# Register loads of the merge-path loops: 32 words for 16 steps on TensorE, gate counts of four turns and ends of eight groups in one load each

## The chip, the cores and the metric

The kernel runs on one core of a Trainium2 chip. The metric is the device time of one execution in microseconds (us), as the median of several runs. A traced execution is longer by some microseconds than the others.

## The reference

Four graph layers, each with a pre-normalisation and a residual, over 50000 nodes of 128 channels and 50000 edges (`src` random, `dst` sorted and denser at low numbers):

```python
h = relu(layernorm(x)); x = x + attention_over_edges(h, edge_index, edge_weight)   # 8 heads, softmax over all edges, out.at[row].add(msgs)
h = relu(layernorm(x)); x = x + gat(h, src, dst)                                   # 4 heads, softmax over the edges of one dst, segment_sum by dst
h = relu(layernorm(x)); x = x + mlp(concat(h, mean of edge_attr by src, u))        # three linear layers with batch norm
h = relu(layernorm(x)); x = x + linear(concat(h, mean of h[dst] by src))           # out[row] = sum of x[col] / degree
```

What matters here are the sums over edges by `src` or by `dst` (`segment_sum`, `.at[].add`) and the reads of a node's row for each of its edges: both walk the edges in sorted order beside the nodes in order.

## The kernel before

Edges are sorted on the chip, twice (by source and by target). 128 sorted edges make an edge tile (391 of them, 392 slots), 128 nodes a node tile (392). Walking both lists in order, as one merges two sorted lists, gives 784 **steps**; a step pairs one edge tile with one node tile. For a step a 128x128 matrix of zeros and ones ("hot") says which edge belongs to which node, and one matmul (two passes of the array in float32, each with its own weight load) adds the edge tile's rows to the node tile in PSUM, or spreads node rows over the edges. Four steps are a **turn** (196 turns, counted by `SG`); four turns are one pass of TensorE's hardware loop `Fori`, 49 passes in all.

The program is a row of stages with a barrier between them. Five of them walk the path; the names in front of the tiles are those of the trace:

- `sc` (`edge_scores`): spreads the query rows over the edges, while GpSimd gathers `kv` rows by indirect DMA. ScalarE builds the hot matrices and opens the gate.
- `bs` (`sum_by_source`): adds 257-wide messages to the nodes. Function `add_along_path` on TensorE, `build_and_gate` on VectorE.
- `gf` (`gather_features`): spreads 4-wide rows over the edges; for each turn TensorE first transposes four hot matrices (`turn`), VectorE copies them to SBUF, then come four matmuls (`expand`). GpSimd gathers `feat` rows by indirect DMA, four a group, and SP stores each group. Transposes of a turn are issued ahead of the matmuls of the turn before.
- `bt` (`sum_by_target`): adds 128-wide messages; the same two functions as in `bs`. Three streams of DMA: `bt_f` in, `bt_x` in, `bt_y` out.
- `l` (`last_layer`): the same with rows gathered by indirect DMA on GpSimd.

Two functions `plan_steps` (stages `plan_s`, `plan_t`) write at run time, for every step, where its edge tile and its node tile lie, as a table of integers, and for every turn, how many edge tiles and node tiles it needs (`gates`, two counts packed in one integer). The stages load these tables to SBUF, and engines read them into registers:

- TensorE reads the 8 numbers of a turn in `offsets` (line 747), once per turn, between the matmuls of two turns. Its sequencer hands matmuls to a queue and goes on; the register load is done by the sequencer itself.
- VectorE (ScalarE in `sc`) reads one gate integer per turn, takes it apart, waits for the two counts, and raises `go` by one (lines 768 to 772); TensorE waits for `go` at each turn.
- ScalarE in `bs`, `bt` and `l` reads for every group of node tiles after which step it is complete (one integer a load), and then copies it out of PSUM.

VectorE's ring of hot matrices holds four turns: the matrix of turn g+2 is built after turn g-2 has run, and `go` for turn g+1 is raised after that build has been handed out.

Of the kernel before, what the change touches and what calls it, by code (L numbers as in the profile page):

```python
# [5 lines left out]
ALU = mybir.AluOpType  # L6
# [569 lines left out]
def plan_steps(nc, c, name, plan):  # L576


    with ExitStack() as ctx:
# [9 lines left out]
        tab, spread, x_tab, m_tab, part = (k_.sb(n, [1, STEPS // Q4, 8], I32) for n in ("tab", "spread", "x_tab", "m_tab", "part"))  # L589
        gates, x_gates, m_gates = (k_.sb(n, [1, STEPS // Q4], I32) for n in ("gates", "x_gates", "m_gates"))  # L590
# [18 lines left out]
        def _(sp):  # L609
# [48 lines left out]
        def _(dve):  # L658
# [34 lines left out]
            by4, at4 = (lambda t: t[:, :].rearrange("o (g q) -> o g q", q=Q4)), at_i[0:1, Q4 - 1:STEPS:Q4]  # L693
            mine(v.tensor_scalar(tab[0:1, :, 0:Q4], by4(at_i), RING - 1, 7, ALU.bitwise_and, ALU.logical_shift_left))
            mine(v.tensor_scalar(spread[0:1, :, Q4:2 * Q4], by4(at_i), 2, None, ALU.logical_shift_left))
            mine.settle()
            mine(v.tensor_scalar(tab[0:1, :, Q4:2 * Q4], by4(nd_i), RING - 1, 7, ALU.bitwise_and, ALU.logical_shift_left))
            mine(v.tensor_scalar(spread[0:1, :, 0:Q4], by4(nd_i), 2, None, ALU.logical_shift_left))
            mine(v.tensor_scalar(gates[:, :], nd_i[0:1, Q4 - 1:STEPS:Q4], 2, 9, ALU.logical_shift_right, ALU.logical_shift_left))
            mine.settle()  # L700
            mine(v.tensor_tensor(gates[:, :], gates[:, :], at4, ALU.bitwise_or))
            mine(v.tensor_copy(ge4[:, :], ge_i[0:1, Q4 - 1:TN:Q4]))
            nd4 = nd_i[0:1, Q4 - 1:STEPS:Q4]
            mine(v.tensor_scalar(x_gates[:, :], nd4, 2, 9, ALU.logical_shift_right, ALU.logical_shift_left))
            mine(v.tensor_scalar(m_gates[:, :], nd4, 1, 9, ALU.logical_shift_right, ALU.logical_shift_left))
            mine(v.tensor_scalar(part[0:1, :, 0], at4, 2, None, ALU.logical_shift_right))
            mine.settle()
            mine(v.tensor_tensor(x_gates[:, :], x_gates[:, :], part[0:1, :, 0], ALU.bitwise_or))
            mine(v.tensor_tensor(m_gates[:, :], m_gates[:, :], at4, ALU.bitwise_or))
            mine.settle()  # L710
            mine(v.tensor_scalar(x_tab[0:1, :, 0:Q4], by4(nd_i), RING - 1, None, ALU.bitwise_and))
            mine(v.tensor_scalar(x_tab[0:1, :, Q4:2 * Q4], by4(at_i), MRING - 2, 8, ALU.bitwise_and, ALU.logical_shift_left))
            mine(v.tensor_scalar(part[0:1, :, Q4:2 * Q4], by4(at_i), 1, None, ALU.bitwise_and))
            mine(v.tensor_scalar(m_tab[0:1, :, 0:Q4], by4(at_i), MRING - 1, None, ALU.bitwise_and))
            mine(v.tensor_scalar(m_tab[0:1, :, Q4:2 * Q4], by4(nd_i), BANKS - 1, 9, ALU.bitwise_and, ALU.logical_shift_left))
            mine.settle()
            mine(v.tensor_scalar(x_tab[0:1, :, 0:Q4], x_tab[0:1, :, 0:Q4], float(QW), None, ALU.mult))
            mine(v.scalar_tensor_tensor(x_tab[0:1, :, Q4:2 * Q4], part[0:1, :, Q4:2 * Q4], float(QW), x_tab[0:1, :, Q4:2 * Q4], ALU.mult, ALU.add))
            mine(v.tensor_scalar(m_tab[0:1, :, 0:Q4], m_tab[0:1, :, 0:Q4], float(MW), None, ALU.mult))
# [57 lines left out]
def add_along_path(nc, pe, steps, hot, m, width, top, low, ps, go, stepped):  # L777
# [3 lines left out]
    with pe.Fori(0, STEPS // Q4 // Q4) as i:  # L781
# [731 lines left out]
def gather_features(nc, c, t, plan, el, er, node_er):  # L1513


    with ExitStack() as ctx:
# [74 lines left out]
        def _(pe):  # L1591
# [900 lines left out]
```

## Time and profile before

| | |
|---|---|
| median of 3 runs | 4708.55 us (4707.99 to 4708.86) |
| the traced execution | 4714.05 us, of which the span is 4712.3 us |
| busy, share of the span | PE 70%, weight loads 55%, VectorE 55%, ScalarE 39%, GpSimd 57% |
| stage `sc`, from first to last gather | 932.5 to 1452.0 us |
| stage `bs`, first to last weight load | 1510.6 to 1864.5 us |
| stage `gf`, first gather to last store | 2299.4 to 2797.4 us |
| stage `bt`, first to last weight load | 2920.7 to 3241.7 us |
| stage `l`, first to last gather | 4193.3 to 4701.4 us |

The stages follow each other, so the time is the sum of the stages, and each has its own limit. Shares over the whole span mix them. In the rows below PE is TensorE's array, PEld its weight loads, PEldq its sequencer, DVE VectorE, ACT ScalarE, POOL GpSimd, SP SyncE; a q behind an engine means its sequencer or queue.

### The profile page before, as it was taken

The page shows a single profiled execution, that of the slowest core. Times are in us where ns is not written, and L with a number is a line of the kernel's source. Part 1 is how long each engine was busy: PE and PEld are TensorE (multiplying, and loading weights), DVE is VectorE, ACT ScalarE, POOL GpSimd, SP SyncE. Part 2 cuts the span into 40 slices and gives each one's busy share as a digit, 9 for nine tenths or more (in the row PEclk, how much of TensorE's full clock was granted, in tenths as well). Part 3 has the DMA queues.
Part 4 walks back from the last instruction along what each step waited for, and adds up shares of the span by engine and source line. Part 5 has one row for each costly group of instructions (what it writes and reads, how often), then busy time and mean ns, then how long its engine had stood idle before and what let it go on. Part 6 is the DMA issues. An engine that isn't in the chain of part 4 may idle for free. (4 is left out here: it accounts for less than half of the span.)

```text
span 4712.3 us, 74697 instructions
## 1 busy us (share of the span) xinstructions
PE 3276.4 (70%) x15619; PEld 2577.8 (55%) x15620; DVE 2572.4 (55%) x7632; ACT 1820.0 (39%) x4057; POOL 2682.4 (57%) x3428
## 2 busy tenths in 40 slices
PE   0125666666663998777899962777888867867676
PEld 0112333355553887666799961565444346656666
DVE  6965666544444433555455547655776667742222
ACT  0003444355552665444200001333555645544443
POOL 0006777677773333777677751334882057767777
PEclk9987999987776999999755556999999989986656
DMA  8907999988884998788433332775667867765554
GB/s 211 246 18 215 297 292 292 283 270 252 256 250 131 290 286 269 250 256 258 145 107 109 107 83 98 245 238 180 202 202 228 282 211 238 241 215 150 151 151 118
DMA packets 699668, 980.26 MB, mean 208 GB/s; under 512 B 76345, under 2 KB 396559, under 8 KB 697374
## 3 DMA queue, kind: packets, MB, share of 16 engines
q1 hardware_dynamic: 474566, 533.21, 36.6%
q10 hardware_dynamic: 153832, 260.30, 17.4%
q0 software_dynamic: 70976, 183.89, 13.9%
q14 instruction: 239, 1.96, 0.1%
q8 instruction: 55, 0.90, 0.1%
HBM read 541.25 MB, written 435.86 MB: 207 GB/s over the span
## 5 line engine op out<-in xcount | busy, mean ns | idle before, releaser
L1370 POOL TENSOR_SCALAR n_hid<-n_x,n_rs,n_nb 128x128 f32<-128x128 f32 x1176 | 510.2, 448 | 258.6 <-DVE n_nb L1362 258.3
L786 PE MATMUL l_ps<-l_m,l_hot 128*128 x1568 | 354.3, 403 | 155.7 <-DVEq L772 155.2
L2327 POOL DMA_INDIRECT l_m<-all_P,l_pay x391 | 390.1, 998 | 124.8 <-issue 90.8
L927 POOL DMA_INDIRECT n_ea<-all_ea_by_edge,n_idx x392 | 371.9, 949 | 133.6 <-issue 119.1
L1557 POOL DMA_INDIRECT gf_f<-all_feat,gf_pay x392 | 376.1, 960 | 122.5 <-issue 119.2
L1107 PE MATMUL sc_ps<-sc_q,sc_hot_t 128*128 x1568 | 321.0, 375 | 177.4 <-ACTq L1088 176.0
L1048 POOL DMA_INDIRECT sc_kv<-all_kv,sc_pay x392 | 374.4, 955 | 120.0 <-issue 117.9
L949 PE MATMUL n_ps_o<-all_wall,n_hidt 128*128 128x400 f32 (+1 forms) x782 | 328.7, 562 | 158.9 <-DVE n_o L967 158.6
L786 PEld LDWEIGHTS l_ps<-l_m,l_hot 128*128 128x128 f32 x1568 | 311.6, 297 | 198.9 <-issue 198.1
L1107 PEld LDWEIGHTS sc_ps<-sc_q,sc_hot_t 128*128 128x128 f32 x1568 | 285.9, 267 | 213.1 <-issue 211.7
L1609 PEld LDWEIGHTS gf_ps_e<-att_node_er,gf_hot_t 128*128 128x128 f32 x1568 | 354.1, 330 | 2.1 <-issue 2.0
L786 PE MATMUL bs_ps<-bs_m,bs_hot 128*128 x1568 | 345.8, 382 | 9.0 <-issue 8.2
L761 DVE TENSOR_TENSOR l_hot<-l_iota,l_krel 128x512 f32<-128x512 f32 x196 | 135.8, 693 | 369.0 <-SPq L2310 255.8
L1609 PE MATMUL gf_ps_e<-att_node_er,gf_hot_t 128*128 x1568 | 331.4, 335 | 1.1 <-issue 0.7
L786 PEld LDWEIGHTS bs_ps<-bs_m,bs_hot 128*128 128x128 f32 x1568 | 294.7, 190 | 60.6 <-issue 19.9
L949 PEld LDWEIGHTS n_ps_o<-all_wall,n_hidt 128*128 128x128 f32 (+1 forms) x782 | 153.2, 210 | 271.6 <-issue 157.3
L786 PE MATMUL bt_ps<-bt_m,bt_hot 128*128 x1568 | 229.4, 291 | 92.8 <-issue 85.2
L834 ACT ACTIVATE n_hid<-n_x,n_nb,n_rs 128x128 f32<-128x128 f32 x391 | 164.5, 483 | 289.0 <-DVE n_nb L827 278.3
L786 PEld LDWEIGHTS bt_ps<-bt_m,bt_hot 128*128 128x128 f32 x1568 | 194.2, 195 | 128.7 <-issue 128.7
L761 DVE TENSOR_TENSOR bs_hot<-bs_iota,bs_krel 128x512 f32<-128x512 f32 x196 | 148.8, 760 | 208.6 <-PE bs_ps L786 196.1
L761 DVE TENSOR_TENSOR bt_hot<-bt_iota,bt_krel 128x512 f32<-128x512 f32 x196 | 183.6, 946 | 143.0 <-PE bt_ps L786 132.4
L1343 DVE BATCH_NORM_STATS2 n_st<-n_x 128x6 f32<-128x128 f32 x1176 | 254.9, 279 | 7.2 <-DMA n_x<-all_x 0.3
(382 smaller groups left out, 7147.9 us busy)
## 6 DMA issues: line engine op xcount, KB each, us to landing
all_kv<-n_o SPq DMA_DIRECT2D x130, 396.0 KB, 3.5
all_sums<-bs_y ACTq DMA_DIRECT2D x98, 514.0 KB, 4.2
n_x<-all_x SPq DMA_DIRECT2D x196, 256.0 KB, 3.5
mlp_z<-all_turned SPq DMA_DIRECT2D x108, 256.0 KB, 4.3
all_turned<-mlp_y ACTq DMA_DIRECT2D x108, 256.0 KB, 3.9
sc_q<-all_q SPq DMA_DIRECT2D x98, 272.0 KB, 4.8
all_q<-n_o SPq DMA_DIRECT2D x130, 204.0 KB, 4.2
all_feat<-n_feat SPq DMA_DIRECT2D x98, 264.0 KB, 2.7
```

What stands on the lines that cost most here:

```text
L761: nc.vector.tensor_tensor(hot[:, g % Q4, :, :], iota[:, :].unsqueeze(1).broadcast_to([P, Q4, P]), krel[:, g * Q4:(g + 1) * Q4].unsqueeze(2 ...
L786: nc.tensor.matmul(ps[:, bass.ds(node[q], width)], hot[:, h, q, :], flat[:, bass.ds(tile[q], width)], start=False, stop=True, skip_group_c ...
L834: ins = self.nc.scalar.activation(out[0:s.p, k, :], x[0:s.p, k, :], ACT.Relu, bias=self.nb[0:s.p, s.h, k:k + 1], scale=self.rs[0:s.p, s.h, ...
L927: pool.indirect_dma_start(ea[:, r % ES, q, :], None, t["ea_by_edge"], bass.IndirectOffsetOnAxis(ap=idx[:, e:e + 1].bitcast(U32), axis=0)). ...
L949: ins = nc.tensor.matmul(ps_o[0:s.p, s.h % 2, k, 0:ROW], hidt[:, s.h, k, 0:s.p], c["wall"][:, :], start=True, stop=True)
L1048: pool.indirect_dma_start(kv[:, g % KG, i, :], None, t["kv"], bass.IndirectOffsetOnAxis(ap=pay[:, e:e + 1].bitcast(U32), axis=0)).then_inc ...
L1107: nc.tensor.matmul(ps[:, bass.ds(tile[s], QW)], hot_t[:, h, s * P:(s + 1) * P], flat[:, bass.ds(node[s], QW)], start=False, stop=True, ski ...
L1343: ins = self.nc.vector.bn_stats(self.st[:, s, q, :], x[:, q, :])
L1370: ins = self.nc.gpsimd.tensor_scalar(out[:, q, :], x[:, q, :], self.rs[:, s, q:q + 1], self.nb[:, s, q:q + 1], ALU.mult, ALU.add)
L1557: pool.indirect_dma_start(f[:, g % SLOTS, q, :], None, t["feat"], bass.IndirectOffsetOnAxis(ap=pay[:, e:e + 1].bitcast(U32), axis=0)).then ...
L1609: nc.tensor.matmul(ps_e[:, bass.ds(tile[q], H1)], hot_t[:, h, q * P:(q + 1) * P], node_er[:, bass.ds(node[q], H1)], start=False, stop=True ...
L2327: pool.indirect_dma_start(m[:, e % RING, :], None, t["P3"], bass.IndirectOffsetOnAxis(ap=pay[:, e:e + 1].bitcast(U32), axis=0)).then_inc(g ...
```

## The change

The tables are laid out step by step (edge place, node place, edge place, ...) and not turn by turn. TensorE reads 32 numbers at the start of each pass of its loop, for the 16 steps of four turns, and no more numbers inside the pass. The two gate counts of a turn have an integer each, already with the 1 added; the engine that gates reads the eight integers of four turns in one load at every fourth turn. ScalarE reads the ends of eight groups (in `bs` of eight node tiles, that is four pairs) in one load. In `gf` the loop of TensorE is cut at another place: the transposes of the first turn stand ahead of the loop, a pass loads its 32 numbers and then does transposes of the next turn and matmuls of this one, four times; the sequence of transposes and matmuls is as before. `plan_steps` makes the tables with 22 VectorE instructions that make or finish table entries, in two batches with one wait between them; the three `tensor_tensor` operations that packed gates go. The rest of the kernel is as it was.

```diff
-def offsets(nc, table, at, top, low):
+def words(nc, engine, table, at, n, low, high):
...
     _, of = nc.values_load_multi_w_load_instructions(
-        table[0:1, bass.ds(at, 2 * Q4)], engines=[PE_], min_val=0, max_val=max(top, low),
-        skip_runtime_bounds_check_because="the table is made of remainders and counts below this bound")
-    return [v.with_bounds(min_val=0, max_val=top) for v in of[0:Q4]], [v.with_bounds(min_val=0, max_val=low) for v in of[Q4:2 * Q4]]
+        table[0:1, at if isinstance(at, slice) else bass.ds(at, n)], engines=[engine], min_val=low, max_val=high,
+        skip_runtime_bounds_check_because="the table holds counts and packed remainders below this bound")
+    return of
+
+
+def pairs(nc, table, at, first, second):
...
+    of = words(nc, PE_, table, at * 2, 2 * Q4 * Q4, 0, max(first, second))
+    return [(of[2 * i].with_bounds(min_val=0, max_val=first), of[2 * i + 1].with_bounds(min_val=0, max_val=second)) for i in range(Q4 * Q4)]
...
     for g in range(SG):
-        gate = dve.value_load(gates[0:1, g:g + 1])
-        dve.wait_ge(landed_, (gate & 511) + 1)
-        dve.wait_ge(primed, ((gate >> 9) & 255) + 1)
+        if g % Q4 == 0:
+            need = words(nc, DVE_, gates, slice(2 * g, 2 * g + 2 * Q4), 2 * Q4, 1, STEPS)
+        dve.wait_ge(landed_, need[2 * (g % Q4)] & 1023)
+        dve.wait_ge(primed, need[2 * (g % Q4) + 1] & 1023)
         dve.wait_ge(hot_ready, g + 1)
         dve.sem_inc(go, 1)
...
     with pe.Fori(0, STEPS // Q4 // Q4) as i:
+        at = pairs(nc, steps, i * Q4 * Q4, top, low)
         for h in range(Q4):
-            tile, node = offsets(nc, steps, i * 32 + h * 8, top, low)
             pe.wait_ge(go, i * Q4 + h + 1)
             for q in range(Q4):
-                nc.tensor.matmul(ps[:, bass.ds(node[q], width)], hot[:, h, q, :], flat[:, bass.ds(tile[q], width)],
+                tile, node = at[h * Q4 + q]
+                nc.tensor.matmul(ps[:, bass.ds(node, width)], hot[:, h, q, :], flat[:, bass.ds(tile, width)],
                                  start=False, stop=True, skip_group_check=True).then_inc(stepped, 1)
...
             for g in range(PAIRS):
+                if g % Q4 == 0:
+                    ends = words(nc, ACT_, node_end, slice(2 * g, 2 * g + 2 * Q4), 2 * Q4, 1, STEPS)
                 if g < PAIRS - 1:
-                    end = act.value_load(node_end[0:1, 2 * g + 1:2 * g + 2], min_val=1, max_val=STEPS)
-                    act.wait_ge(stepped, end)
+                    act.wait_ge(stepped, ends[2 * (g % Q4) + 1] & 1023)
...
-            for h in range(Q4):
-                turn(0, h, True)
-                if h:
-                    expand(0, h - 1)
-            with pe.Fori(1, SG // Q4) as i:
-                turn(i, 0, False)
-                expand(i - 1, Q4 - 1)
-                for h in range(1, Q4):
-                    turn(i, h, False)
-                    expand(i, h - 1)
-            expand(SG // Q4 - 1, Q4 - 1)
+            turn(0, 0, True)
+            with pe.Fori(0, SG // Q4 - 1) as i:
+                at = pairs(nc, spread, i * Q4 * Q4, (TN - 1) * H1, (TN - 1) * H1)
+                for h in range(Q4):
+                    turn(i + (h + 1) // Q4, (h + 1) % Q4, False)
+                    expand(i, h, at)
```

How the instructions now stand, at three places. First TensorE in stage `bt`, from the last step of a turn to the first of the next, inside a pass; ISA and REGISTER_ALU rows are register arithmetic of the sequencer, `bt_steps` is the table. Before:

```order
L786 ISA
L786 MATMUL bt_ps<-bt_m,bt_hot 128x128
L747 ISA
L747 TENSOR_LOAD bt_steps
L784 REGISTER_ALU
L786 ISA
L786 MATMUL bt_ps<-bt_m,bt_hot 128x128
```

and in the changed kernel:

```order
L796 ISA
L796 MATMUL bt_ps<-bt_m,bt_hot 128x128
L793 REGISTER_ALU
L796 ISA
L796 MATMUL bt_ps<-bt_m,bt_hot 128x128
```

The load and the address arithmetic for it are gone from three turns of four; at the head of the loop one wider load stands in their place. In `bs`, `sc` and `l` it is the same.

Second VectorE in `bt`, from one build of hot matrices to the next, where it takes a gate integer apart. Before:

```order
L761 TENSOR_TENSOR bt_hot<-bt_iota,bt_krel 128x512
L768 TENSOR_LOAD bt_gates
L769 REGISTER_ALU x2
L770 REGISTER_ALU x3
L761 TENSOR_TENSOR bt_hot<-bt_iota,bt_krel 128x512
```

and in the changed kernel, with the load that comes at every fourth turn:

```order
L748 TENSOR_LOAD bt_gates
L778 REGISTER_ALU
L779 REGISTER_ALU
L769 TENSOR_TENSOR bt_hot<-bt_iota,bt_krel 128x512
L778 REGISTER_ALU
L779 REGISTER_ALU
L769 TENSOR_TENSOR bt_hot<-bt_iota,bt_krel 128x512
```

Two register operations stand between builds where five and a load stood.

Third TensorE in `gf`, from the head of its loop to the first matmul of a turn; `gf_ps_t` takes the transposes, `gf_ps_e` the matmuls. Before:

```order
L1616 ISA
L1600 REGISTER_ALU
L1602 MATMUL gf_ps_t<-all_ident,gf_hot 128x128 x4
L747 ISA
L747 TENSOR_LOAD gf_spread
L1607 ISA
L1609 ISA
L1609 MATMUL gf_ps_e<-att_node_er,gf_hot_t 128x4
```

and in the changed kernel:

```order
L1626 ISA
L748 TENSOR_LOAD gf_spread
L1611 REGISTER_ALU
L1615 MATMUL gf_ps_t<-all_ident,gf_hot 128x128 x4
L1619 REGISTER_ALU
L1622 ISA
L1622 MATMUL gf_ps_e<-att_node_er,gf_hot_t 128x4
```

The load has moved from behind the four transposes to a place ahead of them, once per pass.

## Rows read from the trace of the kernel before

**Rows 1.** `bs`, `gf`, `bt`: us; busy PE, PEld, DVE, ACT, POOL; clock, DMA share, GB/s.

```profile
1500.00:1872.00 372.00, 355.65 (x1584) 298.68 (x1584) 149.88 (x197) 233.43 (x388) 117.18 (x100) 0.99 0.86 274
2299.00:2800.00 501.00, 478.78 (x2358) 475.75 (x2356) 255.28 (x396) 21.18 (x98) 376.15 (x392) 0.51 0.39 106
2915.00:3247.00 332.00, 234.26 (x1579) 196.02 (x1577) 183.53 (x196) 117.23 (x197) 113.71 (x98) 0.98 0.73 232
```

**Rows 2.** The page's costliest groups: GpSimd's gathers in `l` and `gf` (busy, mean ns, idle before).

```profile
L2327 POOL DMA_INDIRECT l_m<-all_P,l_pay x391 | 390.1, 998 | 124.8 <-issue 90.8
L1557 POOL DMA_INDIRECT gf_f<-all_feat,gf_pay x392 | 376.1, 960 | 122.5 <-issue 119.2
```

**Rows 3.** Who waited for whom in `bt` (total us, times, longest us).

```profile
PE bt_ps L786 <- issue: 85.2, 177, 1.4
PE bt_ps L786 <- DVEq L772: 7.5, 11, 1.2
```

**Rows 4.** Weight loads of four turns of `bt` in order of time (start, us).

```profile
3053.67 0.97 PEld L786 LDWEIGHTS bt_ps<-bt_m,bt_hot 128*128 128x128 f32 x8 [0.46 <-issue]
3055.07 0.97 PEld L786 LDWEIGHTS bt_ps<-bt_m,bt_hot 128*128 128x128 f32 x8 [0.43 <-issue]
3056.86 0.97 PEld L786 LDWEIGHTS bt_ps<-bt_m,bt_hot 128*128 128x128 f32 x8 [0.82 <-issue]
3058.95 0.97 PEld L786 LDWEIGHTS bt_ps<-bt_m,bt_hot 128*128 128x128 f32 x8 [1.13 <-issue]
```

**Rows 5.** TensorE's sequencer, lines 786 and 747, in one turn of `bt`.

```profile
L786 PEldq FUSED_REGOPS  x4: 55/55/55, 3053.6 to 3054.0; - x4
L747 PEldq TENSOR_LOAD <-bt_steps x1: 601/601/601, 3054.2 to 3054.2; - x1
```

**Rows 6.** Register loads by line, ns min/median/max: TensorE 8 integers, SP one.

```profile
L747 PEldq TENSOR_LOAD <-bs_steps x196: 587/784/2204, 1500.7 to 1861.9; - x196
L747 PEldq TENSOR_LOAD <-gf_spread x196: 587/592/1050, 2300.6 to 2774.8; - x196
L747 PEldq TENSOR_LOAD <-bt_steps x196: 587/594/1478, 2915.0 to 3240.1; - x196
...
L2313 SPq TENSOR_LOAD <-l_tile_end x359: 261/268/962, 4216.0 to 4684.7; - x180
```

**Rows 7.** Weight loads of `bs` and `bt` (ns, first and last start); TensorE's waits in `bs`.

```profile
L786 PEld LDWEIGHTS bs_ps<-bs_m,bs_hot x1568: 186/190/190, 1510.6 to 1864.5; 128*128 128x128 f32 x196
L786 PEld LDWEIGHTS bt_ps<-bt_m,bt_hot x1568: 186/192/338, 2920.7 to 3241.7; 128*128 128x128 f32 x196
...
PE bs_ps L786 <- issue: 8.2, 13, 1.2
```

**Rows 8.** A stretch of `bs` without a pause (start, us).

```profile
1699.85 12.32 PEld L786 LDWEIGHTS bs_ps<-bs_m,bs_hot 128*128 128x128 f32 x57
```

**Rows 9.** Stretches as in rows 1: one of the first layer, and the end of `bt`.

```profile
500.00:620.00 120.00, 82.10 (x263) 45.35 (x262) 75.21 (x264) 52.88 (x145) 92.54 (x113) 0.93 0.95 298
3200.00:3242.00 42.00, 30.35 (x213) 25.43 (x211) 19.90 (x23) 11.37 (x19) 6.28 (x6) 1.00 0.35 118
```

**Rows 10.** TensorE in `gf`: weight loads in order of time, and its sequencer.

```profile
2602.64 0.90 PEld L1602 LDWEIGHTS gf_ps_t<-all_ident,gf_hot 128*128 128x128 f32 x4
2603.53 1.83 PEld L1609 LDWEIGHTS gf_ps_e<-att_node_er,gf_hot_t 128*128 128x128 f32 x8
2605.09 0.90 PEld L1602 LDWEIGHTS gf_ps_t<-all_ident,gf_hot 128*128 128x128 f32 x4
...
L1609 PEldq FUSED_REGOPS  x4: 55/55/60, 2602.3 to 2602.7; - x4
L747 PEldq TENSOR_LOAD <-gf_spread x1: 590/590/590, 2603.1 to 2603.1; - x1
```

**Rows 11.** The end of `gf`: last stores, and the copies behind TensorE's last matmul.

```profile
L1541 SPq DMA_DIRECT2D all_gathered<-gf_f x98: 319/320/326, 2306.6 to 2797.4; - x98
L1588 DVE COPY att_er<-gf_ps_e x4: 182/682/692, 2778.9 to 2780.7; 128x512 f32<-128x512 f32 x3, 128x32 f32<-128x32 f32 x1
```

More of the change, by code:

```diff
@@ L588, in plan_steps @@
                                     k_.sb("next_i", [1, STEPS], I32))
[L589 to L590 removed]
+        tab, spread, x_tab, m_tab = (k_.sb(n, [1, STEPS, 2], I32) for n in ("tab", "spread", "x_tab", "m_tab"))
+        part = k_.sb("part", [1, STEPS], I32)
+        gates, x_gates, m_gates = (k_.sb(n, [1, STEPS // Q4, 2], I32) for n in ("gates", "x_gates", "m_gates"))
         ge4 = k_.sb("ge4", [1, GROUPS], I32)
@@ L703, in _ @@
[L703 to L719, printed above, removed]
+            mine(v.tensor_scalar(tab[0:1, :, 0], at_i[:, :], RING - 1, 7, AND, SHL))
+            mine(v.tensor_scalar(tab[0:1, :, 1], nd_i[:, :], RING - 1, 7, AND, SHL))
@@ new lines, in _ @@
+            mine(v.tensor_scalar(spread[0:1, :, 0], nd_i[:, :], 2, None, SHL))
+            mine(v.tensor_scalar(spread[0:1, :, 1], at_i[:, :], 2, None, SHL))
+            mine(v.tensor_scalar(x_tab[0:1, :, 0], nd_i[:, :], RING - 1, None, AND))
+            mine(v.tensor_scalar(x_tab[0:1, :, 1], at_i[:, :], MRING - 2, 8, AND, SHL))
+            mine(v.tensor_scalar(part[:, :], at_i[:, :], 1, None, AND))
+            mine(v.tensor_scalar(m_tab[0:1, :, 0], at_i[:, :], MRING - 1, None, AND))
+            mine(v.tensor_scalar(m_tab[0:1, :, 1], nd_i[:, :], BANKS - 1, 9, AND, SHL))
@@ new lines, in _ @@
+            mine(v.tensor_scalar(x_gates[0:1, :, 0], at4, 2, None, SHR))
+            mine(v.tensor_scalar(gates[0:1, :, 0], at4, 1.0, None, ALU.add))
+            mine(v.tensor_scalar(m_gates[0:1, :, 0], at4, 1.0, None, ALU.add))
+            mine(v.tensor_scalar(gates[0:1, :, 1], nd4, 2, None, SHR))
+            mine(v.tensor_scalar(x_gates[0:1, :, 1], nd4, 2, None, SHR))
+            mine(v.tensor_scalar(m_gates[0:1, :, 1], nd4, 1, None, SHR))
+            mine(v.tensor_copy(ge4[:, :], ge_i[0:1, Q4 - 1:TN:Q4]))
@@ new lines, in _ @@
+            mine.settle()
+            mine(v.tensor_scalar(x_tab[0:1, :, 0], x_tab[0:1, :, 0], float(QW), None, ALU.mult))
+            mine(v.scalar_tensor_tensor(x_tab[0:1, :, 1], part[:, :], float(QW), x_tab[0:1, :, 1], ALU.mult, ALU.add))
+            mine(v.tensor_scalar(m_tab[0:1, :, 0], m_tab[0:1, :, 0], float(MW), None, ALU.mult))
+            mine(v.tensor_scalar(gates[0:1, :, 1], gates[0:1, :, 1], 1.0, None, ALU.add))
+            mine(v.tensor_scalar(x_gates[:, :, :], x_gates[:, :, :], 1.0, None, ALU.add))
@@ L720, in _ @@
+            mine(v.tensor_scalar(m_gates[0:1, :, 1], m_gates[0:1, :, 1], 1.0, None, ALU.add))
             mine.settle()
@@ L1882, in _ @@
             for g in range(GROUPS):
+                if g % 8 == 0:
+                    ends = words(nc, ACT_, group_end, slice(g, min(g + 8, GROUPS)), 8, 1, STEPS)
                 if g < GROUPS - 1:
-                    end = act.value_load(group_end[0:1, g:g + 1], min_val=1, max_val=STEPS)
-                    act.wait_ge(stepped, end)
+                    act.wait_ge(stepped, ends[g % 8] & 1023)
                 else:
@@ L2388, in _ @@
             for g in range(GROUPS):
+                if g % 8 == 0:
+                    ends = words(nc, ACT_, group_end, slice(g, min(g + 8, GROUPS)), 8, 1, STEPS)
                 if g < GROUPS - 1:
-                    end = act.value_load(group_end[0:1, g:g + 1], min_val=1, max_val=STEPS)
-                    act.wait_ge(stepped, end)
+                    act.wait_ge(stepped, ends[g % 8] & 1023)
                 else:
```

62 lines of the change are left out of this document (32 added, 30 removed).

## The prediction

> **What bounds the kernel now.** The stages run one after another, so I read stage by stage. First the gathers of GpSimd: in `l` and `gf` each takes about 0.95 to 1.00 us and then 0.3 us of issue, so 391 and 392 of them fill 390.1 + 124.8 = 515 us and 376.1 + 122.5 = 499 us [rows 2]: those two stages end when GpSimd does. `sc` has the same 392 gathers between 932.5 and 1452.0 us. There TensorE waits, and a faster sequencer on it buys nothing.
>
> That leaves `bs` and `bt`. In `bs` the array is busy 355.65 of 372 us at clock 0.99, the 2.4 GHz level [rows 1], and weight loads follow each other at 12.32 / 57 = 0.216 us [rows 8]. 1568 of them are 339 us; from first to last they took 353.9 [rows 7]. So the array is the limit of `bs` but for 15 us, and TensorE's waits there are "issue", its own sequencer [rows 7].
>
> In `bt` the array is at the same clock but busy only 234.26 of 332 us [rows 1]. TensorE waits 85.2 us for "issue", 177 times, and 7.5 us for VectorE's `go` [rows 3]: nobody is late but its own sequencer. The order in time shows why: a turn's eight weight loads take 0.97 us, but turns start 1.40, 1.79 and 2.09 us apart [rows 4]. The sequencer prepares four steps within 3053.6 to 3054.0, one per 0.13 us, then stands 0.60 us in the register load, and hands out the next turn's first step at 3055.0 at the earliest [rows 4, 5]. By then the array has run dry.
>
> **The change, part by part.**
>
> *bt, TensorE.* A turn with a plain load takes 1.40 us; its four steps are 4 x 0.13 = 0.53, and with 0.10 for the loop's arithmetic and the check of `go` a turn without load takes the sequencer 0.63 us. The turn over the loop's end took 1.79 [rows 4], so branch and loop arithmetic cost 0.39 more. One pass before: 3 x 1.40 + 1.79 = 5.99 us. Measured are 321.0 us [rows 7] / 49 = 6.55, so long loads (up to 1478 ns [rows 6]) add 0.56, or 0.14 each. One pass after: 3 x 0.63 + 1.79 - 0.60 = 3.08 us plus one load of 32 integers. That load is nowhere in the trace. A load of one integer takes SP 261 ns at least, one of 8 takes TensorE 587 [rows 6]: 47 ns per further integer, if the engines' sequencers start a load alike. So 587 + 24 x 47 = 1.71 us. Bounds: 0.59, if width costs nothing; 4 x 0.74 = 2.96, if all of it, with the long loads, goes by width. I take 1.71, since the two widths measured lie on such a line, and 0.25 for long loads, between 0.14 once and four times. A pass: 5.04 us; 48 x (6.55 - 5.04) = 72 us less, if nothing else comes up.
>
> Something does. The stage moves 332 us x 232 GB/s = 77 MB [rows 1]. 5 MB of that go in its last 42 us [rows 9], which would shrink to 32 at the pace above. The other 72 MB now take 290 us. The fastest long stretches of this kernel move 274 (`bs`) [rows 1] and 298 GB/s at a DMA share of 0.95 [rows 9]. At those they take 263 and 242 us; by the sequencer's pace it would be 290 x 5.04 / 6.55 = 223. So DMA becomes the limit, and PE's wait will read `go` or a DMA. At 290 GB/s, near the better rate because all three streams are long rows with buffers ahead: 248 + 32 = 280 us. `bt`: **-52 us** (-37 at 274; -75 if only the sequencer counts; -27 with a load of 2.96: 48 x (6.55 - 6.04)).
>
> *bs, TensorE.* The three lost loads let the sequencer run ahead of an array that needs 1.73 us a turn. At the loop's end the queue must then cover 0.24 from the last step to the load (3054.0 to 3054.2, rounded [rows 5]), the 0.39 of the loop, the load with 1.96, and 0.28 from the load's end to the next weight load (3054.2 + 0.60 to 3055.07 [rows 4, 5]): 2.87 us, or 13 weight loads of 0.216. Can that many be queued? In `gf`, when the sequencer starts a load at 2603.1, two transposes of the running turn, eight weight loads that start at 2603.53 and four that start at 2605.09 are handed out and not yet begun: 14 [rows 10]. VectorE's `go` permits it: it comes for turn g+2 soon after turn g-1 ends, when two turns are left. So the 15 us of pauses should mostly go; 340 us would need 274 x 353.9 / 340 = 285 GB/s, less than the 298 seen. **-9 us** (0 to -14).
>
> *gf, TensorE: the price.* The array is at clock 0.51 there, the 1.2 GHz level, busy 478.78 of 501 us [rows 1], a turn 2605.09 - 2602.64 = 2.45 us, without a pause. Last step handed out 2602.7, the next transposes start 2605.09 [rows 10]: 2.4 us of cover. At the new loop head the load lies inside this: the 0.24, 0.39 and 0.28 of above and the load, 0.91 + 1.71 = 2.62 (long loads are rare in `gf`: median 592 ns [rows 6]), so 0.2 us late, 48 times, 10 us. It is hidden: the copies behind the last matmul end at 2781.4, the last store starts at 2797.4 [rows 11], so TensorE has 16 us and the store's landing, some 18. The cover is gone from a load of about 1.85 us on; each 0.1 us more costs 4.8.
>
> *The rest at nothing.* VectorE and ScalarE load less often; TensorE waited 7.5 us for VectorE in `bt` [rows 3], so little is to be had, and one load of 8 in four turns is off the path, as `go` runs two turns ahead. `plan_steps` keeps its count of long table instructions, and its tables are made while GpSimd gathers rows for the same stage; without that cover it would be a microsecond.
>
> Sum: -52 - 9 = -61 us. The traced execution took 4714.05 us, so 4653; the median of the runs is 5.5 lower: **4647.5**.
>
> **Weighed against the skill.** Eight integers in 587 to 594 ns are 74 ns apiece at most [rows 6]. The Trainium skill ("Runtime: NRT & Kernel Launch", Instruction fetch mechanics) gives about 200 ns per register for a register load, also in bulk, which speaks against this change; it means loads from HBM, and these come from SBUF. The trace does not agree: 8 registers would be 1.6 us. What 32 would cost by it is a rival below.
>
> **The rivals.**
> 1. *The load costs by width* (2.5 to 3 us). For it: long loads exist (2204 ns in `bs` [rows 6]). Against: one integer would then take 74 ns, and takes 261. Then `bt` -27, `bs` -9, `gf` 0.91 + 2.5 - 2.4 = 1.0 late, 48 less 18 = +30: 4702, no change that shows.
> 2. *Slower: the load stalls `gf`.* The same mechanism further up. `bt` gains 48 x (3.47 - load), `gf` loses 48 x (load - 1.49) - 18; with `bs` this crosses zero at 2.76 us. At 3.5 us: `gf` +78, `bt` +1, `bs` -9: 4779.
> 3. *A load of 6.4 us.* A pass of `bt` and of `bs` is 9.48 us against 6.55 and 353.9 / 49 = 7.22, `gf` 4.9 late: +141 + 108 + 218: some 5175. `sc` and `l` hold: eight gathers last 10 us. This is what the skill's 200 ns per register would make of it; by the trace it hardly stands.
> 4. *Width costs nothing* (0.6 to 1.0 us): `bt` then has only the array and DMA as limits. If DMA gives all (298 at a share of 0.95 is 314 at 1), 229 us and a tail of 28: -75; `bs` -13: 4620. The Trainium skill ("DMA: Bandwidth & Descriptors", Latency and other measured facts) speaks of a floor of about 600 ns for a register load; SP's 261 [rows 6] are under it.
> 5. *DMA binds `bt` sooner*, as latency and not as rate: -15, `bs` -9: 4685.
>
> **How the numbers follow.** Forecast 0.68, rival 4 0.10, rival 5 0.07, rival 1 0.08, rival 2 0.05, rival 3 0.02. The likeliest gives 4647.5, by itself from 4625 to 4672 (its bounds of `bt` -37 and -75, `bs` 0 and -14). Range for 8 in 10: 4615 to 4700, from rival 4 to the edge of rival 1. A measurement of this kernel tells 0.2% (9.4 us) from no change. Faster: 0.68 + 0.10 + 0.07 + a third of rival 1 = 0.88; within: 0.05; slower: 0.07.
>
> **What would show it.** The changed trace should have 49 register loads on TensorE in `bt` of about 1.7 us; three turns of four there without a wait for issue; a stretch from first to last weight load of about 268 us, with a DMA share near 0.9 and waits for `go`; in `bs` 340 to 348 us; in `gf` TensorE's end some 10 us later and the last store where it was; `sc` and `l` unchanged to a few us. I am wrong if the load is over 2.5 us, if `bt` stays above 300 us, or if `gf`'s last store moves.

## The result, and the profile after

The changed kernel takes 4678.84 us (median of 4 runs, 4677.21 to 4682.59), the kernel before beside it 4708.27: a ratio of 0.9939, 95% interval 0.9922 to 0.9956. That is 29.4 us less, about half of the forecast 61; the 4647.5 us of the prediction were missed by 31, the range from 4615 to 4700 held.

The profiled execution has a span of 4680.2 us, 32.1 less than before. By stage (from the start of the first to the end of the last instruction that writes one of the stage's tiles; in `gf` that is the last gather, and the stores follow):

```
us       before   after   forecast change   change
plan_s     42.2    40.7          0           -1.5
sc        527.3   529.7          0           +2.4
bs        374.3   361.7         -9          -12.6
gf        499.4   505.2          0           +5.8
bt        333.6   310.6        -52          -23.0
l         521.4   522.1          0           +0.7
```

So `bs` gave a little more than forecast, `bt` less than half, and `gf` lost something that should have been hidden. The windows of the three stages, after (columns as in [rows 1]):

```profile
1502.00:1855.00 353.00, 350.34 (x1584) 301.27 (x1583) 150.58 (x197) 233.22 (x388) 115.15 (x98) 0.99 0.89 287
2286.00:2787.00 501.00, 485.96 (x2356) 481.91 (x2355) 253.49 (x394) 20.95 (x97) 380.99 (x392) 0.51 0.37 105
2906.00:3214.00 308.00, 218.91 (x1580) 207.03 (x1578) 164.06 (x196) 116.91 (x196) 116.60 (x98) 0.90 0.78 250
```

In `bs` the array is now busy 350 of 353 us, and DMA moves 287 GB/s: hardly a pause is left (TensorE's weight loads wait 3.5 us for issue there, before 19.9). In `bt` DMA stands at a share of 0.78, so it does not bind, and the granted clock has gone from 0.98 to 0.90. Who waited for whom in `bt` after (as [rows 3]), and the register loads of TensorE (as [rows 6], ns min/median/max):

```profile
PE bt_ps L796 <- issue: 74.7, 33, 3.3
PE bt_ps L796 <- DVEq L781: 10.9, 10, 2.0
```

```profile
L748 PEldq TENSOR_LOAD <-bs_steps x49: 2138/2473/4038, 1502.0 to 1843.8; - x49
L748 PEldq TENSOR_LOAD <-gf_spread x49: 2127/2132/2152, 2287.4 to 2774.7; - x49
L748 PEldq TENSOR_LOAD <-bt_steps x49: 2129/2716/3983, 2906.6 to 3204.2; - x49
```

TensorE still waits for its own sequencer, more seldom (33 times in place of 177) and longer (3.3 us at most in place of 1.4). The load of 32 integers takes at least 2.13 us, not 1.71, and 2.82 in the mean in `bt`. Weight loads of `bt` in order of time show the new rhythm, to be held against [rows 4]:

```profile
3057.23 3.65 PEld L796 LDWEIGHTS bt_ps<-bt_m,bt_hot 128*128 128x128 f32 x32 [1.51 <-issue]
3063.48 5.28 PEld L796 LDWEIGHTS bt_ps<-bt_m,bt_hot 128*128 128x128 f32 x32 [2.60 <-issue]
```

Sixteen steps run without a stop, as forecast, and then comes one pause. The second row is also the lower clock: the same 32 weight loads last 5.28 us in place of 3.65. In `gf`, GpSimd's gathers (as [rows 2]) and the stage's end (as [rows 11]):

```profile
L1570 POOL DMA_INDIRECT gf_f<-all_feat,gf_pay x392 | 381.0, 972 | 123.5 <-issue 119.2
```

```profile
L1570 POOL DMA_INDIRECT gf_f<-all_feat,gf_pay x392: 941/947/1565, 2286.5 to 2785.7; - x196
L1554 SPq DMA_DIRECT2D all_gathered<-gf_f x98: 319/320/327, 2293.3 to 2789.2; - x98
L1601 DVE COPY att_er<-gf_ps_e x4: 180/680/692, 2786.3 to 2788.1; 128x512 f32<-128x512 f32 x3, 128x32 f32<-128x32 f32 x1
```

Counted from the first gather, VectorE's copies behind TensorE's last matmul begin at 499.8 us (before: 2778.9 - 2299.4 = 479.5), the last store at 502.7 (before: 498.0). TensorE is 20 us later and still ends ahead of the stores. But the gathers themselves take 381.0 us in place of 376.1, and the stores follow them.

### The profile page after: what moved, and what is told of

It reads as the page before. It is cut to its first block and busy times, and to the rows that moved or that the text cites. A ratio compares the mean times of both kernels' runs of the same rounds, so it can differ in the third digit from the quotient of the medians.

```text
span 4680.2 us, 69592 instructions
## 1 busy us (share of the span) xinstructions
PE 3239.2 (69%) x15619; PEld 2586.0 (55%) x15620; DVE 2550.2 (54%) x7636; ACT 1810.6 (39%) x4057; POOL 2698.6 (58%) x3428
## 5 line engine op out<-in xcount | busy, mean ns | idle before, releaser
L796 PE MATMUL l_ps<-l_m,l_hot 128*128 x1568 | 332.5, 388 | 177.9 <-DVEq L781 141.9
L1570 POOL DMA_INDIRECT gf_f<-all_feat,gf_pay x392 | 381.0, 972 | 123.5 <-issue 119.2
L796 PEld LDWEIGHTS l_ps<-l_m,l_hot 128*128 128x128 f32 x1568 | 296.4, 285 | 214.6 <-issue 214.1
L796 PE MATMUL bt_ps<-bt_m,bt_hot 128*128 x1568 | 213.5, 302 | 85.8 <-issue 74.7
L1597 DVE COPY gf_hot_t<-gf_ps_t 128x512 f32<-128x512 f32 x196 | 135.5, 692 | 244.7 <-PE gf_ps_t L1615 244.7
L796 PEld LDWEIGHTS bt_ps<-bt_m,bt_hot 128*128 128x128 f32 x1568 | 204.9, 215 | 95.0 <-issue 94.9
```

Source lines behind the costliest of these rows:

```text
L796: nc.tensor.matmul(ps[:, bass.ds(node, width)], hot[:, h, q, :], flat[:, bass.ds(tile, width)], start=False, stop=True, skip_group_check=T ...
L1570: pool.indirect_dma_start(f[:, g % SLOTS, q, :], None, t["feat"], bass.IndirectOffsetOnAxis(ap=pay[:, e:e + 1].bitcast(U32), axis=0)).then ...
```

## The experiments

My theory after the result: the mechanism was right, the size of the register load wrong, and two things came on top that the prediction did not have, the clock in `bt` and the gathers in `gf`. The rivals: the gain comes from VectorE's and ScalarE's rarer loads; DMA binds `bt`; the load is long because of the traffic beside it. For all kernels, one pass (16 steps) of `bt`, worked out from the starts of TensorE's register loads, the loads in it, what is left, the time at the 1.2 GHz level between the first load and the last pass (and in how many stretches), and the stage's extent, in us:

```
kernel                  integers/load   pass  loads  rest   1.2 GHz     bt
before                    4 x  8        6.68   2.84  3.83   10.8 (4)   333.6
changed                   1 x 32        6.20   2.82  3.37   58.6 (16)  310.6
e1 gf_behind              1 x 32        6.24   2.84  3.40   54.6 (15)  314.3
e2 sides_only             4 x  8        6.70   2.85  3.84    3.4 (1)   334.9
e3 ladder                 1 x 32        6.12   2.74  3.37   44.4 (13)  306.4
e4 bt_thin                1 x 32        5.92   2.53  3.39   47.6 (14)  298.1
e5 after_again            1 x 32        6.17   2.77  3.40   61.4 (16)  311.2
e6 halves                 2 x 16        5.82   2.40  3.42    0         291.8
e7 seven                  1 x 32        5.75   2.79  2.97   30.7 (9)   289.8
e8 packed                 1 x 16        6.52   1.26  5.25   54.6 (16)  325.9
e9 both                   2 x 16        5.60   2.50  3.10    0.6 (1)   281.5
e10 thin_both             2 x 16        5.50   2.32  3.18    3.4 (1)   277.2
e11 two_at_head           2 x 16        6.51   2.91  3.60   64.9 (18)  327.8
```

The four kernels with the same loop in `bt` (changed, e1, e3, e5) have 306.4 to 314.3 us there and 2.74 to 2.84 us of loads, so differences smaller than these tell little.

**e1, gf's load behind the transposes.**

```
             for h in range(Q4):
                 turn(i + (h + 1) // Q4, (h + 1) % Q4, False)
+                if h == 0:
+                    at = pairs(nc, spread, i * Q4 * Q4, ...)
                 expand(i, h, at)
```

> The changed kernel, with one thing moved: in gf the register load of 32 integers on TensorE stands behind the four transposes of a pass's first turn, not ahead of them. Theory A (the load and the loop's end are longer than the cover that TensorE's queue gives, 0.41 us in each of 48 passes): with four transposes more handed out ahead of the load, a pass goes back to 9.81 us, PE's wait of 15.4 us for issue at the transposes of gf goes, the stage ends with the stores behind GpSimd's gathers again, some 5.7 us earlier, and the whole is about 4673. Theory B (gf's extra 5.7 us come from its gathers or stores, not from the load's place): a pass may shorten, but the stage's extent stays at about 511 us and the whole at 4679.

4672.24 us, ratio 0.9935 (0.9918 to 0.9951), which the whole alone does not tell from the changed kernel's. The stage does: `gf` 497.2 us in place of 505.2.

```profile
L1573 POOL DMA_INDIRECT gf_f<-all_feat,gf_pay x392 | 374.1, 954 | 122.4 <-issue 119.1
```

```profile
L748 PEldq TENSOR_LOAD <-gf_spread x49: 2128/2429/2533, 2287.6 to 2766.6; - x49
```

```profile
PEld gf_ps_e L1625 <- issue: 14.9, 46, 2.2
```

Both theories were half wrong. The stage shrank, but TensorE got only a part of its cover back: at its new place the load takes 2.43 us in place of 2.13, TensorE's weight loads still wait 14.9 us for issue, now at the matmuls behind the load, and a pass is (2766.6 - 2287.6) / 48 = 9.98 us, where the changed kernel has 10.15 and [rows 6] give 9.73. What shrank with the pass is the gathers, 374.1 us in place of 381.0 (374 to 376 also in e6, e7 and e9 to e11, which have the load at this place too).

**e2, only VectorE's and ScalarE's parts.**

```
-        at = pairs(nc, steps, i * Q4 * Q4, top, low)
         for h in range(Q4):
+            at = pairs(nc, steps, i * Q4 * Q4 + h * Q4, top, low, 4)     # 8 integers, in every loop
```

> Only VectorE's and ScalarE's parts of the change: tables in the new order, eight gate counts or eight ends in one load on those two engines, and TensorE with a register load of 8 integers per turn as before (in gf behind the turn's transposes, as before). Theory A (the gain comes from TensorE's own loads, once in 16 steps in place of once in 4): bt stays at about 6.55 us a pass and bs at about 7.2, the whole is 4708 within 0.2%. Theory B (the single-word loads of VectorE and ScalarE collided with TensorE's and made those long: in the kernel before, TensorE's long loads in bt overlap loads on ScalarE): TensorE's loads of 8 in bt fall from a mean of 740 ns towards 600, a pass to about 6.0 to 6.2 us, bt ends 17 to 25 us earlier, and the whole is about 4685 to 4692, so that most of the change's gain would be these engines'.

4709.3 us, ratio 1.0009 (0.9999 to 1.0018): nothing. TensorE's loads are what they were in [rows 6]:

```profile
L748 PEldq TENSOR_LOAD <-bt_steps x196: 587/593/1575, 2915.8 to 3241.8; - x196
```

The whole gain is TensorE's. ScalarE loads an eighth as often in `bt` here and the long loads stay, so their overlaps with ScalarE's in the trace of before are not their cause.

**e3, a ladder of widths.**

```
+    at = pairs(nc, ..., n)       # n steps: 1 in sc, 2 in l, 4 in gf, 8 in bs, 16 in bt
-    if g % Q4 == 0: need = words(nc, ACT_, gates, ..., 8, ...)          # sc
+    if g % 16 == 0: need = words(nc, ACT_, gates, ..., 32, ...)
```

> A ruler of register loads on TensorE, one width in each stage, everything else as in the changed kernel: 2 integers for each step in sc, 4 for two steps in l, 8 for a turn in gf, 16 for two turns in bs, 32 for four turns in bt; ScalarE in sc loads 32 gate counts for 16 turns in place of 8 for four. Measured so far: 587 ns at least for 8 on TensorE, 2127 for 32, and 261 to 272 for one on SyncE and ScalarE, 545 for 8 on ScalarE. Theory A (a line on each engine, of its own slope): TensorE takes 73 + 64 n, so about 200 ns for 2, 330 for 4, 587 for 8, 1100 for 16, 2127 for 32; ScalarE takes 233 + 39 n, so about 1480 for 32. Theory B (a line up to 8 integers, as the prediction had it, and a steeper one behind it, on any engine): TensorE takes about 305 for 2, 400 for 4, 587 for 8 and 1100 for 16, and ScalarE about 2085 for 32. The time of the whole: bt as in the changed kernel, bs between the two kernels, gf as before; sc and l unchanged unless their many small loads are longer than a gather of four tiles.

```profile
L748 PEldq TENSOR_LOAD <-sc_spread x784: 531/535/1680, 937.3 to 1670.5; - x196
L748 PEldq TENSOR_LOAD <-l_steps x392: 328/335/873, 4371.4 to 4877.0; - x196
L748 PEldq TENSOR_LOAD <-gf_spread x196: 587/592/987, 2502.5 to 2976.6; - x196
L748 PEldq TENSOR_LOAD <-bs_steps x98: 1104/1608/2186, 1717.3 to 2058.4; - x98
...
L748 PEldq TENSOR_LOAD <-bt_steps x49: 2127/2644/3787, 3115.9 to 3409.4; - x49
...
L748 ACTq TENSOR_LOAD <-sc_gates x13: 550/1969/2162, 933.6 to 1650.2; - x13
```

Theory A for 4 to 32 integers on TensorE: 328, 587, 1104 and 2127 ns lie on 71 + 64 n within 10 ns. On ScalarE theory A failed: 32 take 1969 where it had 1480, and a line from the 545 for 8 at the slope of TensorE would have 2081. Neither theory for fewer: 2 integers take 531 ns on TensorE, more than 4 do and twice the 261 to 272 of one on SP and ScalarE. Loads of one and two integers seem to go by some 265 ns apiece, a price list of their own (one on TensorE was not tried), and my line through SP's single word joined points of two lists. (With a load in each step TensorE's sequencer became the limit of `sc`: 747 us in place of 530, and the single run 4885.34.)

**e4, thin data in bt.**

```
-    sp.dma_start(f[...], f_rows[:, g * Q4 * FEAT:(g + 1) * Q4 * FEAT])
+    sp.dma_start(f[...][:, 0:66], f_rows[:, g * Q4 * FEAT:g * Q4 * FEAT + 66])
-    act.dma_start(x[:, g % BANKS, :], x_rows[:, g * Q4 * C:(g + 1) * Q4 * C])
+    act.dma_start(x[:, g % BANKS, 0:64], x_rows[:, g * Q4 * C:g * Q4 * C + 64])
```

> The changed kernel, but in bt the loads of both inputs bring only an eighth of their columns (as many DMAs are issued and waited for; the buffers are cleared once at the stage's start, so part of the sum that bt makes is left out); the results are stored whole. Theory A (the DMA traffic of bt, 250 GB/s, stretches TensorE's loads of 32 integers there from 2.13 us to a mean of 2.82): the loads in bt fall to 2.13 to 2.3 us and a pass from 6.14 to about 5.5 to 5.6 us. Theory B (the traffic does not matter; the length comes from other engines' instructions or loads): the mean load stays at 2.7 to 2.9 us and a pass at about 6.1. In both a granted clock nearer to 1 would shorten the passes a little more, and is told apart by the passes at full clock alone (5.97 us in the changed kernel).

```profile
L748 PEldq TENSOR_LOAD <-bt_steps x49: 2130/2524/2942, 2906.4 to 3190.6; - x49
```

```profile
2906.00:3190.00 284.00, 212.24 (x1540) 198.49 (x1541) 185.28 (x195) 114.98 (x193) 115.01 (x99) 0.92 0.36 109
```

Between the two (a single run): with 109 GB/s in place of 250 the mean load falls from 2.82 to 2.53 us and the pass by the same 0.28. What is left of a pass stays at 3.4. So the traffic of `bt` lengthens loads, by 0.29 of the 0.69 us over bare, and DMA limits nothing else. The rate alone is not all of it: in `gf`, at 105 GB/s, the same load takes 2.13 us.

**e5 to e7, long pause and loop.** e5 is the changed kernel once more. e6 and e7 have gf's load moved; then in `bt` (e6), and in `bs` and `bt` (e7):

```
e6:  for h in range(Q4):
         if h % 2 == 0:
             at = pairs(nc, steps, ..., 8)        # 16 integers
e7:  with pe.Fori(0, STEPS // Q4 // Q4 // 7) as i:
         for k in range(7):
             at = pairs(nc, steps, (i * 7 + k) * Q4 * Q4, top, low)
```

> The changed kernel itself once more, beside the next ones on the same chip, so that they can be compared with it and not only with the kernel before. Expected 0.993 to 0.995 of the time before; in bt TensorE's granted clock falls to the 1.2 GHz level again for some 50 to 60 us in 15 to 20 stretches (before: 10 to 17 us in 2 to 4 stretches), the stage lasts 308 to 315 us.

> As the kernel with gf's load moved behind the first transposes, and in bt two loads of 16 integers, one for two turns each, in place of one of 32 for four. In bs a load of 16 took 1104 ns at least and 1620 in the mean, so two cost TensorE's sequencer about as much as one of 32 (2820 to 2840): 2.2 us bare, some 2.9 to 3.2 with the long ones. Theory A (the 1.2 GHz level in bt comes from the long pause, 2 to 3 us, that one long load makes in the array's work once a pass): with two pauses of half the length the granted clock stays at 2.4 GHz nearly throughout, under 20 us at the lower level, and bt is 4 to 10 us shorter, about 305, if the two loads are not much longer than one. Theory B (it comes from something else, say from the smaller share of time in which loads hold the sequencer): still 50 to 60 us at the lower level, and bt at 310 to 318 us.

> As the kernel with gf's load moved, and in bs and bt seven passes of 16 steps written out in each turn of TensorE's loop, which then goes round 7 times in place of 49. Theory A (TensorE's sequencer is what a pass of bt lasts: 3.1 us of steps and loop plus the load): 42 of 49 loop ends at 0.39 us go, bt is 16 us shorter, about 297; bs, at the array's pace already, is unchanged within 3 us; the whole about 4656. Theory B (bt's pass is set by DMA or by VectorE's go, and the sequencer only fills the time): bt stays at 308 to 315 us. Theory C (the longer body has to be fetched, and that costs what the branches gave): bt longer than 315.

e5: 4677.71 us, ratio 0.9942 (0.9926 to 0.9959); clock and stages repeat, the gathers of `gf` too (380.6 us). e6: 4651.21, ratio 0.9890 (0.9874 to 0.9907). e7: 4650.88, ratio 0.9895 (0.9879 to 0.9912). Weight loads of e6 in order of time, its register loads, and `bt`'s window:

```profile
3059.66 1.86 PEld L799 LDWEIGHTS bt_ps<-bt_m,bt_hot 128*128 128x128 f32 x16 [1.16 <-issue]
3062.21 1.86 PEld L799 LDWEIGHTS bt_ps<-bt_m,bt_hot 128*128 128x128 f32 x16 [0.69 <-issue]
```

```profile
L748 PEldq TENSOR_LOAD <-bt_steps x98: 1102/1108/1876, 2893.8 to 3175.5; - x98
```

```profile
2893.00:3175.00 282.00, 202.14 (x1553) 181.30 (x1552) 164.59 (x196) 115.69 (x194) 118.42 (x98) 1.00 0.84 270
```

With two pauses, 0.69 and 1.16 us here, the clock never falls (1.00), and the two loads together are shorter than the one was, 2.40 against 2.82 us. `bt` is 19 us shorter than in the changed kernel, more than theory A gave. The loads make 0.42 x 48 = 20 us of that. The rest of a pass is no shorter, 3.42: one load more seems to have a start of its own (rests of 3.13 and 3.32 are the medians of passes at full clock in the changed kernel and here), which eats what the clock gives. e7 bears out its theory A: the rest of a pass falls by 0.4 us, `bt` by 21 (16 expected), and `bs` stays (363.0).

**e8, packed.**

```
-    of = words(nc, PE_, table, at * 2, 2 * Q4 * Q4, ...)
-    return [(of[2 * i], of[2 * i + 1]) for i in range(Q4 * Q4)]
+    of = words(nc, PE_, table, at, Q4 * Q4, ...)
+    return [(w & 65535, w >> 16) for w in of]
```

> The changed kernel with both offsets of a step in one integer (the second shifted left by 16): TensorE loads 16 integers for 16 steps in place of 32 and splits each with an AND and a shift on registers, one more register instruction a step. Theory A (a load goes by width, 71 + 64 n ns, and register arithmetic between the matmuls costs some 0.09 us an instruction): the load falls from 2130 to about 1100 ns bare, 16 more register instructions take 1.4 us back, a pass of bt stays within 0.3 us of 6.2, and gf's load, at 1.1 us under its cover of about 1.5, delays nothing there, unless the arithmetic does. Theory B (register arithmetic is hidden beside the matmuls' issue): the pass falls by 1.0 to 1.3 us, bt by 40 to 60, and the whole to about 4625.

```profile
L755 PEldq TENSOR_LOAD <-bt_steps x49: 1102/1115/2034, 2888.8 to 3201.5; - x49
...
L803 PEldq ALU_OP  x2352: 32/32/36, 1506.4 to 4665.6; - x196
L803 PEldq FUSED_REGOPS  x2352: 80/84/84, 1506.5 to 4665.7; - x196
```

```profile
L1577 POOL DMA_INDIRECT gf_f<-all_feat,gf_pay x392 | 371.9, 949 | 122.2 <-issue 119.2
```

Theory A: the loads shrink by 1.56 us a pass, and the rest grows by 1.88, 0.117 us a step. An ALU_OP of 32 ns and a longer FUSED_REGOPS (84 in place of 55 ns [rows 5]) ahead of each step are 61 ns of that; where the other 56 come from stays open. `bt` lasts 325.9 us, worse than in the changed kernel. In all 4674.11 (a single run), since `gf` (494.9 us) and `l` (515.9) were shorter.

**e9 to e11.** e9 joins e1, e6 in `bs` and `bt`, and e7 in `bt`; e10 is e9 with e4's thin data; e11 is e6 with both loads of `bt` at the pass's head:

```
e11: at = pairs(nc, steps, i * Q4 * Q4, top, low, 8) + pairs(nc, steps, i * Q4 * Q4 + 8, top, low, 8)
     for h in range(Q4):
```

> What the runs so far point to, together: gf's load behind the pass's first transposes; in bt two loads of 16 integers in a pass and seven passes written out in each turn of the loop; in bs two loads of 16. Theory A (a pass of bt is what TensorE's sequencer needs: 3.42 us beside loads of 2.40, less 0.39 x 6/7 for loop ends): 5.4 to 5.5 us a pass in place of 6.20, bt about 275, the whole about 4636. Theory B (DMA binds before that, as the prediction had it at 280 us for bt): bt stays at 285 to 292 us, TensorE waits for VectorE's go and no longer for issue, the DMA share in bt is near 0.9, and the whole is 4645 to 4651.

> The kernel of these edits together, and in bt the loads of both inputs bring an eighth of their columns (the buffers cleared once, part of bt's sum left out). Theory A (sequencer): a pass like the one with whole loads, less what the register loads shorten, 5.2 to 5.5 us. Theory B (DMA): if the kernel with whole loads stands above 5.6 us, this one falls to 5.2 to 5.4.

> As the kernel with gf's load moved, and in bt two loads of 16 integers, but one right behind the other at the head of a pass: the pause in the array's work stays in one piece, the instructions are the short ones. Theory A (the pause in one piece brings the 1.2 GHz level): 40 us or more at the lower level again, bt at 305 to 316 us. Theory B (two shorter instructions, or two loads of a length of their own, are what helped): no stretch at the lower level, bt at about 292. The two loads together tell the rest: 2.2 to 2.5 us, if a long single load collects the extra (0.69 us over its bare 2.13), or 2.8, if the place at the head of the pass does.

e9: 4640.6 us, ratio 0.9856 (0.9839 to 0.9872), the best of all here. TensorE's waits in its `bt`, and the window:

```profile
PE bt_ps L798 <- DVEq L781: 41.3, 54, 1.1
PE bt_ps L798 <- issue: 28.1, 44, 1.4
```

```profile
2890.00:3170.00 280.00, 206.78 (x1555) 182.79 (x1554) 156.96 (x200) 115.10 (x193) 117.76 (x100) 0.98 0.85 277
```

A pass is 5.60 us, between the theories, and now VectorE's `go` is the larger wait (41.3 against 10.9 us in the changed kernel). Thin data change little (e10, a single run: 5.50, `go` 30.3 us over 45 times), so DMA does not hold it either. `go` was the larger wait in e6 already (45.8 us); that it is the next limit is read from the waits and was not tried. e11 (4683.29, a single run) tells the clock apart: two short loads, but one pause.

```profile
L748 PEldq TENSOR_LOAD <-bt_steps x98: 1101/1448/2086, 2892.3 to 3206.4; - x98
```

```profile
2897.00:3205.00 308.00, 212.68 (x1530) 203.87 (x1531) 162.51 (x192) 114.49 (x192) 114.48 (x98) 0.89 0.75 239
```

The 1.2 GHz level is back (64.9 us in 18 stretches), and the two loads take 2.91 us together, about as long as the single one; with the second load's start on top, `bt` is even longer than theory A had it. So the lower level goes with the one pause at the head of a pass, not with the width of the instruction: all eight kernels with one pause a pass have 31 to 65 us of it in `bt`, also e8, whose single load is one of 16 and whose pauses are 1.58 us in the median and 2.51 at most. e6, with the pause in halves, has none, and e9 and e10 have one stretch each, in the stage's first pass. The Trainium skill ("TensorE: Matmul & The Clock Gate", Part 1: The HAM clock gate) has the lower level as the default, released by the array's activity; these runs agree: 0 us of it with the pause in halves (e6), 31 to 65 with it in one piece (changed, e1, e3, e4, e5, e7, e8, e11).

For the extra length of the loads the place at the head of a pass is a finding of `bt` alone. In `bs`, where the array does not pause, two loads of 16 a pass, spread, take 3.24 us together (e3, 2 x 1.62) and one of 32 takes 2.52; and e8's load of 16 at the head in `bt` is only 0.16 us over its bare 1.10.

## Why the prediction was half right

**What bounds the kernel** was read rightly. `sc` and `l` did not move (+2.4 and +0.7 us), VectorE and ScalarE had nothing to give (e2), and `bt` hung on TensorE's sequencer (e7).

**bt, the load: the step that failed.** "587 + 24 x 47 = 1.71 us" took its slope from SP's one integer and TensorE's eight. The slope is 64 ns (e3), so the bare load is 2.13; and "0.25 for long loads" was 0.69, so 2.82 in place of 1.96. The prediction's own sum with this load is 48 x (6.55 - 3.08 - 2.82) = 31 us, against 23 measured. The remaining 8: the rest of a pass was 3.37 and not 3.08, that is 14 us, with VectorE's `go` and the lower clock in it (its median in passes at full clock, 3.13, is near the forecast's), less 6, because a pass before, counted by its register loads, was 6.68 and not 6.55. How much of the 14 is the clock stays open: passes with some of it were 0.58 us longer in the changed kernel, and only 0.08 in e5. All three signs of being wrong that the prediction named came: a load over 2.5 us (2.82), `bt` above 300 (310.6), and `gf`'s last store moved (4.7 us, counted from the first gather).

**bt, DMA as the limit** did not come into play: 250 GB/s at a share of 0.78 after. Nor does it in e9, at 277 GB/s and almost the forecast length of 280 us; that the length fits is luck, since thin data (e10) left it nearly the same.

**bs** gave 12.6 us for the forecast 9, by the forecast mechanism: with pauses gone the weight loads run from 1512.1 to 1853.5, which is 341 us for the 340 named.

```profile
L796 PEld LDWEIGHTS bs_ps<-bs_m,bs_hot x1568: 186/190/190, 1512.1 to 1853.5; 128*128 128x128 f32 x196
```

The load there was longer too (2.52 us in the mean), so the queue covers 0.91 + 2.52 = 3.43 us, more than the 2.87 asked of it.

**gf, the price at nothing**, is the second step that failed: "It is hidden" took GpSimd's gathers to run free of TensorE. TensorE is late in each pass, by 10.15 - 9.73 = 0.42 us (the formula with 2.13 gives 0.64), 20 us in all and 2 more than the slack of 18. That alone would have moved the stage by some 2 us. What ended it, though, is GpSimd: in the changed kernel 47 of 392 gathers took over 1.0 us (before 15, e8 5), one in nearly every pass, and every one of them started while VectorE's one-hot compare of `gf` (`gf_hot`, 0.68 us) was running. The 251 gathers that started with no compare under way took 0.946 us in the mean, as before (0.944), and none of them over 1.0. Both orders, from the changed kernel's timeline (start, us):

```profile
2499.84 0.95 POOL L1570 DMA_INDIRECT gf_f<-all_feat,gf_pay  x1 [0.30 <-issue]
2500.39 0.68 DVE L1590 TENSOR_TENSOR gf_hot<-gf_iota,gf_krel 128x512 f32<-128x512 f32 x1
...
2503.25 0.68 DVE L1590 TENSOR_TENSOR gf_hot<-gf_iota,gf_krel 128x512 f32<-128x512 f32 x1
2503.60 1.15 POOL L1570 DMA_INDIRECT gf_f<-all_feat,gf_pay  x1 [0.30 <-issue]
```

VectorE's compares wait for TensorE's transposes, so they come at TensorE's pace, and the gathers fall in step with it. Between the 41st and the 361st gather, eight of them (one pass) take 10.22 us in the changed kernel and 10.06 in e1, and TensorE's own passes there, from its register loads, are 10.22 and 10.06 as well. Before, TensorE's pass of 9.81 was shorter than eight undisturbed gathers, 8 x (0.944 + 0.305) = 9.99, and eight took 10.11. e1 moved one instruction of TensorE alone, and the gathers followed. So lateness of TensorE was not free up to a slack of 18 us: it cost 49 x (10.22 - 10.11) = 5 us. The Trainium skill ("SBUF — State Buffer", SBUF: two separate sides) says that VectorE and GpSimd share a pair of ports, held for a whole instruction, also by a VectorE operation with two inputs from SBUF against a GpSimd one that reads there. The trace agrees for the gathers that start under a compare (141, mean 1.019 us) and shows nothing the other way round: 195 of the 196 compares began during a gather and took 0.68 us as ever. That this lock is the cause was not tried by itself.

**The rivals.** Rival 1, a load that costs by width, is nearest to what happened: it gave 4702 and had a chance of 0.08. Its objection, "one integer would then take 74 ns, and takes 261", was the line again. It put `bt` at -27 (measured -23; the sum written for it, 48 x (6.55 - 6.04), is 24 and not 27) and `gf` at +30 (measured +6: a pass was late by 0.42 and not by 1.0). Rivals 2 and 3 had the load too long, rivals 4 and 5 too short or the wrong limit. The range held because it reached to rival 1; the likeliest case, from 4625 to 4672 by itself, did not.

**Left open** is why a load is longer at the head of `bt`'s long pause: thinner traffic took off 0.29 of its 0.69 us (e4), and two loads of 16 lost 0.51 of theirs when they stood apart (e6 against e11), but in `bs` standing apart made them longer. Which neighbour does it, and why gf's load grew by 0.3 us at its new place in e1, I could not tell from the traces.

## What to carry to other kernels

Before a price is drawn as a line through two widths, make sure that both rows are of the same kind of instruction on the same engine; the smallest form may have a price list of its own. Fewer and wider loads pay only for the fixed part (71 of 587 ns here), and one long stop in place of four short ones can cost the clock of the engine behind it. Two loads of 16, spread, beat one of 32 by 19 us in `bt`, nearly all of it because they were shorter together. And a stage that ends with GpSimd's gathers can move although none of their instructions did: here they fell in step with VectorE's compares, and so with a TensorE that had become slower than they were.

## What the runs showed of the hardware that I had not expected

- A register load from SBUF on TensorE takes 328, 587, 1104 and 2127 ns for 4, 8, 16 and 32 integers, but 531 for two. The Trainium skill ("DMA: Bandwidth & Descriptors", Latency and other measured facts) has a floor of about 600 ns; the 328 and SP's 261 [rows 6] lie under it.
- The granted clock of TensorE in `bt` stood at the 1.2 GHz level in 16 stretches with one pause a pass (1.51 and 2.60 us in the rows above, 3.3 at most) and in none with two (0.69 and 1.16 in those of e6, 1.7 at most), for the same matmuls.
- A gather by indirect DMA on GpSimd that started while VectorE's compare of two SBUF tiles was running took 1.019 us in the mean, one that did not 0.946 (changed kernel), and a pass of eight gathers settled at TensorE's pace to 0.01 us.
- Splitting a packed integer on TensorE's sequencer costs 0.117 us a step, nearly as much as handing out the step (0.13 [rows 5]) and more than the 64 ns for which the second integer is loaded.
